# Eight routing groups, expert loads inside the second attention, and unread products on TensorE

## What was changed

The groups end with batches 3, 7, 9, 11, 12, 13, 14, 15. Ahead of the loop, TensorE no longer waits for the weights and their scaled forms; it waits for each ahead of its first use. GpSimd adds the bias for batch 0 before it scales the weights. VectorE's memsets of the key tiles move into the loop, at `p == 6` of `u` = -5 and -4. The residual of the last four batches is computed by VectorE. Scatters are issued at other points for `u >= B - 2`. The first three weight loads, the first four table loads and the first four gathers of the experts are issued at the end of the second attention; the weights take the memory of the exponentials (`w`). TensorE makes products of constants that nobody reads: one ahead of each piece for `u < -2` and for `u > B`, and 24 after the last.

```diff
--- before.py
+++ after.py
@@ -585,8 +585,16 @@
 CAP = TOKENS
 ROWS = (E - 1) * CAP + TILES * P
 
-ENDS = (3, 7, 10, 12, 14, 15)
+ENDS = (3, 7, 9, 11, 12, 13, 14, 15)
 MOST = 8
+
+AHEAD = 4
+TABLES = AHEAD + 2
+METAS, XS, WS = 2 * TABLES, AHEAD + 1, 3
+
+
+def token(const, j):
+    return bass.IndirectOffsetOnAxis(ap=const["meta_of"][j % METAS][:, 0:1].bitcast(U32), axis=0)
 
 
 def attend_again(nc, dram, const):
@@ -622,6 +630,8 @@
     group_at = {end: g for g, end in enumerate(ENDS)}
     tiles_of = [range(TC * (ENDS[g - 1] + 1 if g else 0), TC * (ENDS[g] + 1)) for g in range(len(ENDS))]
     PICKS, PLACES = 15, 7
+
+    LATE = B - 4
 
     def number():
         n, s = 0, 0
@@ -686,7 +696,7 @@
         nmh = [sb(f"nmh{r}", [NH, S], F32R) for r in range(2)]
         nml = [sb(f"nml{r}", [NH, S], F32R) for r in range(2)]
         masked_scores = [sb(f"masked_scores{r}", [P, S + P]) for r in range(SCORES)]
-        w = [sb(f"w{g}", [P, 4, W2]) for g in range(QUADS)]
+        w = const["w_of"]
         oT = [sb(f"oT{h}", [P, 2, S]) for h in range(2)]
         rec = [sb(f"rec{h}", [P, TC, HQ]) for h in range(2)]
         o = [sb(f"o{r}", [P, TC, NH, HD]) for r in range(2)]
@@ -718,6 +728,8 @@
 
         def by_expert(tile, n):
             return tile[:, 0:E * (n + 1)].rearrange("p (e t) -> p e t", e=E)
+
+        PLANNED = (PICKS + PLACES) * len(ENDS) + 12
 
         def picked(g):
 
@@ -813,9 +825,19 @@
                         store(u - 2)
                     if 0 <= u - 10 < E:
                         second_weights(u - 10)
+                sp.wait_ge(w_used, QUADS * B)
+                sp.wait_ge(routed, PLANNED)
+                for j in range(WS):
+                    e = sp.value_load(const["expert"][0:1, j:j + 1], min_val=0, max_val=E - 1)
+                    sp.dma_start(const["w13"][j][:], dram["w13"][bass.ds(e, 1)].rearrange("e (c p) o -> p (e c) o", p=P)).then_inc(
+                        const["w13_in"][j], 16)
                 for r in range(2):
                     sp.wait_ge(r_stored[r], 16 * B // 2)
                     sp.wait_ge(h2_stored[r], 16 * B // 2)
+                sp.wait_ge(sent, 16 * 2 * NT)
+                for j in range(AHEAD):
+                    row = sp.value_load(const["start"][0:1, j:j + 1], min_val=0, max_val=ROWS - P)
+                    sp.dma_start(const["meta_of"][j][:], dram["slots"][bass.ds(row, P)]).then_inc(const["meta_in"][j], 16)
 
             @block.gpsimd
             def _(pool):
@@ -887,6 +909,7 @@
                     nc.gpsimd.memset(tile[:, :, 1:], 1.0).then_inc(same_set, 1)
                     nc.gpsimd.memset(tile[:, :, 0:1], 0.0).then_inc(same_set, 1)
                 pool.wait_ge(w_in, W_DMAS)
+                add_bias(0)
                 for out, tile in ((cos4, cos), (sin4, sin)):
                     nc.gpsimd.tensor_copy(out[:].rearrange("p t (r j) -> p (t r) j", j=JJ),
                                           tile[:].rearrange("p t (r j) -> p (t r) j", j=1).to_broadcast([P, TC * HD, JJ])).then_inc(w_scaled, 1)
@@ -898,7 +921,6 @@
                         nc.gpsimd.tensor_scalar(out, src, ln1[:, cc:cc + 1], None, ALU.mult).then_inc(w_scaled, 1)
                     nc.gpsimd.tensor_scalar(wqkv[:, cc, ROPED * HD:QKV], raw[:, cc, ROPED * HD:QKV], ln1[:, cc:cc + 1], None,
                                             ALU.mult).then_inc(w_scaled, 1)
-                add_bias(0)
                 waiting = []
                 for u in range(FIRST, LAST + 1):
                     for p in range(HP):
@@ -911,17 +933,17 @@
                             add_bias(u + 6)
                         if p == 3 and 0 <= u + 5 < B:
                             scale(u + 5)
-                        if p == 4 and 0 <= u - 2 < B:
+                        if p == 4 and 0 <= u - 2 < LATE:
                             residual(u - 2)
                         if p == 5 and 0 <= u - 2 < B:
                             scale2(u - 2)
                         if p == 6 and 0 <= u + 4 < B:
                             rope_sum(u + 4, 0)
                         if p == 5 and u - 4 in group_at:
-                            if u == 7:
+                            if u == ENDS[0] + 4:
                                 pool.wait_ge(const["padded"], 16 * (1 + -(-ROWS // P // P)))
                             waiting += [(group_at[u - 4], t, way) for t in tiles_of[group_at[u - 4]] for way in range(2)]
-                        many = 2 if u >= B else p % 2
+                        many = 4 * (p > 5) if u >= B else 2 * (p in (1, 3, 7)) if u >= B - 2 else p % 2
                         for g, t, way in waiting[:many]:
                             pool.wait_ge(routed, placed(g))
                             scatter(t, way)
@@ -929,7 +951,12 @@
                 for g, t, way in waiting:
                     pool.wait_ge(routed, placed(g))
                     scatter(t, way)
-                pool.wait_ge(sent, 16 * 2 * NT)
+                for r in range(2):
+                    pool.wait_ge(h2_stored[r], 16 * B // 2)
+                for j in range(AHEAD):
+                    pool.wait_ge(const["meta_in"][j], 16)
+                    nc.gpsimd.indirect_dma_start(const["x_of"][j][:], None, dram["h2"], token(const, j),
+                                                 bounds_check=TOKENS + P - 1).then_inc(const["x_in"][j], 16)
 
             @block.vector
             def _(dve):
@@ -1034,6 +1061,12 @@
                     nc.vector.tensor_copy(const["logits"][:, TC * b:TC * b + TC, :].rearrange("p t e -> p (t e)"),
                                           ps1[m % RING][:, 0:TC * E]).then_inc(ring_used[m % RING], 1)
 
+                def residual_late(b):
+                    used(dve, item_at["o2", b])
+                    dve.wait_ge(r_out, b)
+                    dve.wait_ge(r_stored[b % 2], 16 * (b // 2))
+                    nc.vector.tensor_tensor(r_[b % 2][:], x1[b % KEPT][:], z2[b % 2][:], ALU.add).then_inc(r_out, 1)
+
                 steps = [0]
 
                 def step(ins):
@@ -1149,16 +1182,12 @@
                     step(vec.scalar_tensor_tensor(sf[:], const["iota_j"][0:1], float(P), sf[:], ALU.mult, ALU.add))
                     last_step()
                     step(vec.tensor_copy(const["start"][:], sf[:]))
-
-                for u in range(SLOTS):
-                    for par in range(2):
-                        r0 = 64 * par + 2 * HD
-                        nc.vector.memset(ks[u][r0:r0 + HD + 2, :, :].bitcast(F32), 1.0).then_inc(k_ones, 1)
+                    assert steps[0] == PLANNED, steps
+
                 for r in range(2):
 
                     nc.vector.memset(mx[r][:], 0.0).then_inc(mx_zeroed, 1)
                 dve.wait_ge(mx_zeroed, 2)
-                dve.wait_ge(w_scaled, 2 + 3 * DC)
                 for u in range(FIRST, LAST + 1):
                     for p in range(HP):
                         if p == 0 and 0 <= u - 1 < B:
@@ -1167,6 +1196,8 @@
                             add_x(u + 5)
                         if p == 3 and 0 <= u - 2 < B:
                             add_z(u - 2)
+                        if p == 3 and LATE <= u - 2 < B:
+                            residual_late(u - 2)
                         if p == 3 and u - 4 in group_at:
                             places(group_at[u - 4])
                         if p == 7 and 0 <= u + 4 < B:
@@ -1186,7 +1217,14 @@
                         if p == 5 and 0 <= u - 3 < B:
                             logits(u - 3)
                         if p == 5 and 0 <= u + 4 < B:
+                            if u + 4 == 0:
+                                dve.wait_ge(w_scaled, 2 + 3 * DC)
                             rope(u + 4, 0)
+                        if p == 6 and u + 5 in (0, 1):
+                            for k in (2 * (u + 5), 2 * (u + 5) + 1):
+                                for par in range(2):
+                                    r0 = 64 * par + 2 * HD
+                                    nc.vector.memset(ks[k][r0:r0 + HD + 2, :, :].bitcast(F32), 1.0).then_inc(k_ones, 1)
                         if p == 6 and 0 <= u - 2 < B:
                             norm(u - 2)
                         if p == 6 and u - 3 in group_at:
@@ -1451,6 +1489,10 @@
                     nc.tensor.matmul(out, const["ones"][:], by_expert(before[k], n)[:, :, 0:n], start=False, stop=True).then_inc(
                         ring_ready[m % RING], 1)
 
+                def idle_pass(out):
+
+                    nc.tensor.matmul(out[:, 0:2 * P], const["ident"][:], const["mask2"][:], start=True, stop=True)
+
                 def totals():
                     g = len(ENDS) - 1
                     n, m = len(tiles_of[g]), item_at["tot", 0]
@@ -1458,15 +1500,21 @@
                     nc.tensor.matmul(ps1[m % RING][0:1, 0:E], const["ones"][:, 0:1], by_expert(before[g % 2], n)[:, :, n], start=True,
                                      stop=True).then_inc(ring_ready[m % RING], 1)
 
-                pe.wait_ge(w_in, W_DMAS)
```

(46 more changed lines are left out.)

## The computation

```python
# x, ctx: 16 x 256 x 256 (batch, tokens, width), float32
x = x + xattn(layernorm(x), ctx, ctx)          # 16 heads of 16, softmax, projection with biases
x = x + ffn(layernorm(x), ...)

def ffn(x, ln1_w, ln2_w, wqkv, wo, gate_w, w13, w2):
    h = rmsnorm(x, ln1_w)
    qkv = h @ wqkv.T                            # 16 query heads, 4 key and value heads, of 16
    q, k = rope(q), rope(k)
    probs = softmax(where(causal, q @ k.T * HD ** -0.5, min))
    x = x + (probs @ v) @ wo.T
    h = rmsnorm(x, ln2_w).reshape(-1, 256)      # 4096 tokens
    rprobs = softmax(h @ gate_w.T)              # 8 experts
    topw, topi = top_k(rprobs, 2)
    topw = topw / sum(topw)
    out = 0
    for e in range(8):                          # only the two chosen have a weight
        g = silu(h @ w1[e].T) * (h @ w3[e].T)   # width 512
        out = out + (g @ w2[e].T) * wfull[:, e:e + 1]
    return x + out
```

## The kernel as it stood

| | |
|---|---|
| median of 3 runs | 1271.24 us (1267.45 to 1275.43) |
| the profiled execution: its time | 1269.59 us |
| its span in the profile | 1267.8 us |
| PE (TensorE matmul) busy | 1089.9 us, 86% |
| DVE (VectorE) busy | 650.4 us, 51% |
| ACT (ScalarE) busy | 488.1 us, 38% |
| POOL (GpSimd) busy | 545.5 us, 43% |
| second attention, first instruction | 361.75 us |
| experts, first product by weights | 861.57 us |

### Profiler output for the unedited kernel

How to read it: one execution, slowest core, us unless ns; L and a number is a source line. 1 busy time by engine, 2 the same in 40 slices (tenths; PEclk the granted TensorE clock), 3 DMA queues, 4 the chain that set the end, 5 groups by cost and what they waited for, 6 DMA issues and landing times. The chain is left out here.

```text
span 1267.8 us, 26195 instructions
## 1 busy us (share of the span) xinstructions
PE 1089.9 (86%) x8800; PEld 861.1 (68%) x8800; DVE 650.4 (51%) x2168; ACT 488.1 (38%) x1078; POOL 545.5 (43%) x825
## 2 busy tenths in 40 slices
PE   2799999999835879999998999308999999999996
PEld 1566666665423556776665666307999999999996
DVE  5688888878023666888887763221222222222121
ACT  1256667666412145766565555101111111111111
POOL 4322112210024244766687667643444444444443
PEclk9999999999558788999998977658999999999999
DMA  3988888784034363646464532208888788877872
GB/s 109 148 138 136 134 139 136 121 108 70 18 97 87 66 100 61 138 93 126 74 110 75 99 82 67 68 4 263 231 237 240 239 231 237 248 239 230 236 228 65
DMA packets 117015, 175.24 MB, mean 138 GB/s; under 512 B 27533, under 2 KB 78004, under 8 KB 116884
## 3 DMA queue, kind: packets, MB, share of 16 engines
q1 hardware_dynamic: 100720, 155.35, 54.0%
q0 software_dynamic: 15680, 17.78, 7.4%
q10 hardware_dynamic: 484, 0.43, 0.1%
HBM read 106.94 MB, written 22.39 MB: 102 GB/s over the span
## 5 line engine op out<-in xcount | busy, mean ns | idle before, releaser
L1650 PEld LDWEIGHTS psum<-p_xT,p_w 128*128 128x128 f32 x2272 | 266.7, 193 | 8.9 <-issue 4.7
L1650 PE MATMUL psum<-p_xT,p_w 128*128 128x128 f32 x2272 | 267.3, 277 | 4.8 <-DMA p_w<-in_w 4.3
L1589 POOL DMA_INDIRECT out<-p_y,p_meta x71 | 111.4, 1569 | 192.1 <-DMA out<-p_y,p_meta 101.4
L290 DVE TENSOR_REDUCE s_mx<-psum 128x2 f32<-128x512 f32 x256 | 163.4, 685 | 42.9 <-PE psum L449 42.3
L1606 DVE TENSOR_TENSOR p_gT<-psum,p_sg 128x512 f32<-128x512 f32 x71 | 49.1, 692 | 248.0 <-PE psum L1650 248.0
L383 ACT ACTIVATE s_w<-psum 128x512 f32<-128x512 f32 x256 | 138.7, 596 | 67.0 <-PE psum L462 65.9
L1206 ACT ACTIVATE s_w<-psum 128x384 f32<-128x384 f32 x256 | 113.5, 490 | 85.9 <-PE psum L1333 83.9
L826 POOL TENSOR_SCALAR_AFFINE_SELECT s_w<-s_w 128x256 f32<-128x256 f32 x256 | 100.6, 409 | 93.4 <-ACT s_w L1206 91.6
L1660 PE MATMUL psum<-kept,p_gT 128*128 x568 | 134.4, 380 | 0.8 <-DVE p_gT L1606 0.4
L1624 ACT ACTIVATE p_sg<-psum 128x512 f32<-128x512 f32 x71 | 42.4, 597 | 226.6 <-PE psum L1650 226.6
L939 DVE CUSTOM_DVE_ANT_0 s_masked_scores<-psum,mask 128x256 f32<-128x256 f32 x256 | 107.1, 418 | 40.4 <-PE psum L1320 40.4
(11 more groups left out here) (188 smaller groups left out, 2270.4 us busy)
## 6 DMA issues: line engine op xcount, KB each, us to landing
p_w<-in_w SPq DMA_DIRECT2D x71, 1024.0 KB, 5.1
s_qs<-s_qh SPq DMA_DIRECT2D x128, 128.0 KB, 5.0
s_x<-in_x SPq DMA_DIRECT2D x32, 256.0 KB, 4.0
s_qs<-s_ql SPq DMA_DIRECT2D x64, 128.0 KB, 4.6
s_ks<-s_kh SPq DMA_DIRECT2D x64, 128.0 KB, 6.5
s_c<-in_ctx SPq DMA_DIRECT2D x16, 256.0 KB, 5.2
s_ks<-s_kl SPq DMA_DIRECT2D x32, 128.0 KB, 7.4
q1o<-s_o SPq DMA_DIRECT2D x16, 256.0 KB, 4.8
```

The source lines that it names most:

```text
L290: nc.vector.tensor_reduce(mx[u % 2][:, :, col(h)], ps0[n % SCORES][:].rearrange("p (c k) -> p c k", k=S), AX.X, ALU.max).then_inc(score_us ...
L1589: nc.gpsimd.indirect_dma_start(out, token(j), y[j % 2][:], None, bounds_check=TOKENS - 1, oob_is_err=False, compute_op=ALU.add).then_inc(y ...
L1650: mm = nc.tensor.matmul(out[:, f, :], w13[j % WS][:, c, at0:at0 + P], xT[j % 2][:, c, :], start=(c == 0), stop=(c == DC - 1))
```

## Measured

New time over old: 0.9927, so faster.

The changed kernel takes 1258.16 us (median of 19 runs, 1248.64 to 1269.47), the kernel before 1269.67 us beside it (19 runs, 1256.44 to 1284.03). The ratio is 0.9927, 95% interval 0.9899 to 0.9955: it is faster, by 0.7% or about 9 us. The ratio leaves out executions more than 1.5% above the fastest of their kernel, three of the kernel before and one of the changed; the medians of all differ by 11.5 us. The profiled execution took 1253.89 us, and its span is 1252.2 us.

What follows compares the result with a forecast made beforehand. The prediction took TensorE to be full from the first expert tile on and the gain to lie in its waits at both ends of the second attention: 5 + 20 + 2 - 2 = 25 us, so 1246 us, range 1234 to 1260.

Steps and rivals of the forecast that it cites:

- 5 us at the start: Start of the second attention: first projection near 371.5 instead of 377.05, bias ahead of weight scaling; 5 us counted.
- 18 up to the last scatter: End of the second attention: last scatter, at 840.4 before, to come 13 us sooner, and 5 more for the plan's tail.
- 9 us at one batch and 3 at the next: End of the second attention: chosen scatter places and residual on VectorE give back about 9 us, then 3.
- less 5 for the plan's shorter tail: Behind the last plan: smaller last groups leave 4 scatters of 1.27 us instead of 12; 5 us less.
- the loads of tables, tokens and weights ... move ahead of the end of the phase: Before the experts: loads starting at 851.01 move earlier; first expert product near 841, 20 us sooner, the 12 included.
- 2 us to the tables: Chain from the last scatter to the first expert product: loading the tables takes 2 us.
- The end of the phase behind the gathers: Before the experts: the 9.6 us from the last scatter's end to 851.01 stay, now behind the gathers.
- The memsets ... take perhaps 2 back: Start of the second attention: memsets ahead of the first rotation's second half take perhaps 2 us of the gain.
- 2 us won by the clock, 2 lost by the queue: Lifted clock at the end gives 2 us; two more routing groups and about 56 unread products cost about 2.

## Review

### Why the prediction was wrong

The prediction was 1246 us, some 25 us less than before, and it gave 0.86 to a gain of over 1%. The kernel took 1258.16 us against 1269.67: the direction was right, the size was not. The ratio is 0.9927 (0.9899 to 0.9955), under 1%. In the stages of the profiles the forecast had 5 us at the start, 18 up to the last scatter (13 for GpSimd's part, 5 for a shorter tail) and some 2.6 behind it; measured were 0.7, 11.3 and a loss of 3.9, and 1.3 between the first two. So 4.3, 6.7 and 6.5 us are missing.

**The main cause of what was gained: GpSimd's schedule.** The scale factors of the last batches are computed by GpSimd, and before they stood behind a row of scatters and a residual; TensorE waited 9.25 us for h, the normalised tokens that the routing starts from. The change moves the residuals of the last four batches to VectorE and most scatters to other places. From a batch's z, the sum that is normalised, to its h it then took 4.3 and 5.8 us for the last two batches, against 12.7 and 8.3, and from the last exponential's end to the last scatter's end the time fell from 52.7 to 41.4 us. With GpSimd's schedule alone put back, and everything else kept, that stretch is 49.5 us and the kernel takes 1271.29 us, 0.9982 of before (0.9939 to 1.0024). The two intervals just touch, but the stretch was 41.4 to 43.6 us in all six profiles with the new schedule. So without this part nothing is left of the gain that can be measured; what the rest wins and loses cancels. The prediction had this step right: 9 us at one batch and 3 at the next, where 8.5 and 2.4 were measured. (Its chain then took off 13 for the two, not 12.)

**The first step that failed: "less 5 for the plan's shorter tail".** The plan works out which expert each tile of table rows belongs to; 4 scatters of 1.27 us were to be left behind it instead of 12. But before the change 4 started behind the plan's end too, and 3 do now: the row of 12 was the 8 of batches 13 and 14, whose places were known at 824.5, and the last batch's 4. From the last batch's h to the last scatter's end it was 21.7 us before and is 22.2. The scatters that no longer stand ahead of the scale factors were only moved behind them: with the last factors done, GpSimd issues 18 in one row, 1.28 us each, from 800.79 to 823.73, and the plan is ready 3.8 us ahead of the last one's end. So of the 18 us forecast up to there 11.3 came, and of those 1.8 go to a stretch that took 3.7 us at a granted clock of 1.00 and 5.5 us at 0.74 before; two profiles with the new schedule have 5.5 us there as well.

**The second step that failed: "the loads of tables, tokens and weights ... move ahead of the end of the phase", with the first product near 841.** That was to be 18.6 us after the last scatter's end, for which the forecast had 822.4. It was 25.07 us, and 21.19 before. The sum gave 2 us to the tables and nothing to what comes ahead of them. But in this kernel SyncE waits for all scatters to complete before it loads the tables. Measured were 8.28 us to the table loads, 4.13 to the first gather, 5.03 for four gathers, 6.51 for the end of the phase and 1.12 for turning x. Term by term:
- What comes ahead of the table loads was left out: 4.40 us from the last scatter's end, with no weight load in flight. The last scatter's packets are done within 0.8 us of that end; the rest holds its completion and SyncE's own work.
- The collision was left out: SyncE starts 3 MB of weights at 820.99, while scatters are still going out, and no scatter packet moves from 822 to 826. With them the table loads start after 8.28 us instead of 4.40, and reach the first gather after 4.13 us instead of 2.65. With only the order of the two turned, the first product came 22.5 us after the last scatter. The kernel took 1253.53 us, 0.9872 of before (0.9794 to 0.995), which can't be told from the changed kernel.
- The end of the phase behind the gathers was forecast at 9.6 us and took 6.5; but all of the chain of tables and gathers now stands ahead of it. (The 9.6 was misread: from the last scatter's end, 840.38, to the table loads at 851.01 it was 10.6 us before.)

With the early loads undone entirely, the first product comes 18.4 us after the last scatter, and the kernel takes 1253.57 us, 0.9889 of before (0.9826 to 0.9953). By the medians that is 4.6 us less than the changed kernel, but the two intervals overlap; what is shown beyond chance is the stage, 18.4 against 25.1 us.

The Trainium skill ("DMA: Bandwidth & Descriptors", Anatomy of one DMA — SWDGE (gpsimd) path) gives about 2 us as the fixed part of such a DMA, most of it the wait for the write's receipt. The measured 4.40 us from the end of the last scatter's issue to the next load's start is longer, and it holds SyncE's wait and its reading of the row numbers too.

**The start: 5 us forecast, 0.7 measured.** The first projection did move 5.6 us forward. "The memsets ... take perhaps 2 back" is the step that was mis-sized: four memsets at 1.18 us from start to start, set between the halves of the first rotation, hold the second half back, which is not until 5.9 us after the first. With all eight put ahead of the loop the halves were 2.1 us apart and the first score came 43.8 us after the first load instead of 48.4. VectorE had been idle ahead of the loop anyway.

**The unread products: 2 us won by the clock, 2 lost by the queue.** They do lift the clock, from 0.50 to 0.66 and 1.00 in the two stretches from 800 to 820 us. Without any of them the first score came after 47.3 us, within what profiles with them have (46.6 to 48.4). At the end they cost TensorE's order 2.3 us, from the last batch's h to the plan (18.4 us with, 16.1 without), and that is hidden: from the z of the last batch but one to the last scatter's end it is 37.7 us with and 37.9 without them, since GpSimd's row of scatters ends last. The kernel's 0.9934 of before without them can't be told from 0.9927. The 24 behind the last end 21.9 us ahead of the first expert work, whose first product group still took 5.24 us (5.74 before, 3.73 at the upper clock). That the terms cancel was right; that the lifted clock gives 2 us was not seen.

**What the prediction left out** is that the experts' phase is not of one length. The same code took 403.4 us from the first product to the end in the changed kernel, where no wait of TensorE for a gather shows, and 411.4 with only the memsets moved, where it waited for gathers three times, 2.5 us in all. With both the memsets and the early loads undone it took 413.5, and the kernel 1256.28 us, though the first score and the first product each came sooner in their stages (43.7 and 18.3 us). Against that, differences of 4 us are not to be told in the kernel's time from so few runs. Why the length differs was not tested.

### What to carry to other kernels

A load moved ahead helps only if what it waits for is there, and if nothing small and urgent shares the DMA engines with it: send the small transfers that gate a chain first, the megabytes after them. An engine that is idle most of the time can still hold the chain, when it takes long descriptor work in order ahead of a few short instructions; put those first. Work moved from ahead of them to behind them still has to be added up where it lands: here it became a row of 18 scatters that ended last. Fill work and memsets belong where an engine has nothing to do by the timeline, not between two halves of a step that others wait for.

### What the runs showed of the hardware that was not expected

- A scatter of 128 rows of 8 bytes costs GpSimd 1.28 us from start to start, and the table load that waits for the last one starts 4.40 us after its end with idle DMA engines, 8.28 us beside 3 MB of weight loads. From the last scatter packet to the table load it is 3 to 3.6 us in both; the difference is the packets' delay.
- The clock fell back to the lower level in the 21.9 us without products (0.54 on the mean from 826.0 to 847.6, 0.50 from there to 849.0): the 32 products of the first expert tile took 5.24 us, at a mean of 0.72, against 3.73 us later at 1.00. A clock that was lifted at the end of one phase wasn't kept to the next.
- The same work between the last exponential and the next z, without a wait of TensorE, took 3.7 us in four profiles (granted clock 1.00) and 5.5 us in four (0.72 to 0.74).
